# Chunks 1 to 3 of an adapter leave token layout by block transposes and DMA instead of TensorE

### Which function is being tuned?

```python
x = x + layernorm(x + relu(x @ w1 + b1) @ w2 + b2) * gamma + beta   # L0; w1: 256x64, w2: 64x256, by sequence
x = x + gate_e * expert_ffn(x) + gate_s * shared_ffn(x)             # L1: 256 -> 1024 (gate, up) -> 256, twice
x = x + x @ W[subject] + b                                          # L2: 256x256
x = x + concat(ffn(x) @ W2, ffn(x) @ We[subject])                   # L3: 256 -> 1024 -> 192 + 64
```

### What does the change do?

Chunks 1 to 3 no longer use TensorE to leave token layout. VectorE transposes each chunk's z in 32x32 blocks into the memory of chunk 0's z (`l0_flip_blocks`), and 16 DMAs on SyncE's queue carry the blocks to their places in the chunk's own z (`spread_blocks`: 32 partitions, eight pieces of 128 bytes each). `l0_finish` then reads z from SBUF rather than PSUM. A block transpose of chunk 2 or 3 waits until the 16 DMAs of the chunk before have landed. Chunk 3's adapter products move to steps 5 and 6 from steps 11 and 12, and its norm to steps 7 to 13; the finishes of chunks 1 and 2 come at steps 11 and 12 instead of 8 and 10. The way of chunk 0 stays.

```diff
...
 ROW = 128
+Q = 32
+NQ = P // Q
 TPB = NT // KB
...
-        l0_h_ps = [ps[:, n, 0:TPB * P] for n in (0, 4, 6, 5)]
+        l0_h_ps = [ps[:, n, 0:TPB * P] for n in (0, 4, 6, 6)]
         l0_first = [ps[:, n, 0:D] for n in (2, 3, 6, 7)]
-        l0_a_ps = [[ps[:, n], ps[:, m]] for n, m in ((2, 3), (5, 4), (6, 7), (4, 5))]
-        l0_t_ps = [ps[:, n:n + KB, :] for n in (0, 6, 4, 4)]
+        l0_a_ps = [[ps[:, n], ps[:, m]] for n, m in ((2, 3), (5, 4), (6, 7), (6, 7))]
+        l0_t_ps = ps[:, 0:KB, :]
+        blocks = z[:, 0].rearrange("p n d -> p (n d)").rearrange("p (q m t) -> p q m t", q=NQ, t=Q)
+        turned = [z[:, c].rearrange("p n (k t) -> p (n k) t", k=KB) for c in range(NC)]
...
         l0_norm, l0_t, l0_x1 = (sem("l0_" + n) for n in ("norm", "t", "x1"))
+        l0_flip = sem("l0_flip")
+        turn_landed = [sem(f"turn_landed{c}") for c in range(NC)]
         first_a, first_x = sem("first_a"), sem("first_x")
...
+            def load_piece(q, source):
+                sp.wait_ge(pieces_split, q - SLOTS + 1)
+                sp.dma_start(raw[:, q % SLOTS, 0:source.shape[-1]], source).then_inc(raw_landed[q % SLOTS], 16)
+            def spread_blocks(c):
+                sp.wait_ge(l0_flip, c)
+                for a in range(NQ):
+                    for q in range(NQ):
+                        sp.dma_start(turned[c][q * Q:(q + 1) * Q, :, a * Q:(a + 1) * Q],
+                                     blocks[a * Q:(a + 1) * Q, q]
+                                     ).then_inc(turn_landed[c], 16)
...
             load_pieces(Q_S, NF, rows(l1_s))
+            spread_blocks(1)
             load_l2(Q_L2A, 0)
-            load_pieces(Q_L3, NF, rows(l3_w))
+            spread_blocks(2)
+            for j in range(SLOTS):
+                load_piece(Q_L3 + j, rows(l3_w)(j))
+                if j == SLOTS - 2:
+                    spread_blocks(3)
+            load_pieces(Q_L3, NF, rows(l3_w), first=SLOTS)
             load_we(Q_WE0, 0)
...
                 if c == 3:
-                    pe.wait_ge(l0_x1, KB * 3)
+                    pe.wait_ge(l0_z, KB * 2)
                 for k in range(KB):
...
-            def l0_turn(c, between=()):
-                if c == 1:
-                    pe.wait_ge(l0_z, KB * 2)
-                if c == 2:
-                    pe.wait_ge(e_saved, 1)
+            def first_turn(between):
                 for n in range(NT):
-                    pe.wait_ge(l0_norm, NT * c + n + 1)
+                    pe.wait_ge(l0_norm, n + 1)
                     for k in range(KB):
-                        mm = pe.transpose(l0_t_ps[c][:, k, n * P:(n + 1) * P], z[:, c, n, k * P:(k + 1) * P], ident[:])
+                        mm = pe.transpose(l0_t_ps[:, k, n * P:(n + 1) * P], z[:, 0, n, k * P:(k + 1) * P], ident[:])
                         if n == NT - 1:
...
-            WOVEN = {0: [(l0_adapted, 1, range(TPB, NT))], 3: [(l0_adapted_pair, 2)], NF - 1: [(l0_turn, 1)],
-                     NF + 2: [(l0_turn, 2)], NF + 3: [(l0_hidden, 3)], NF + 4: [(l0_adapted_pair, 3)]}
+            WOVEN = {0: [(l0_adapted, 1, range(TPB, NT))], 3: [(l0_adapted_pair, 2)],
+                     5: [(l0_hidden, 3)], 6: [(l0_adapted_pair, 3)]}
...
             keep_busy(2)
-            l0_turn(0, between=range(TPB))
+            first_turn(between=range(TPB))
             l0_hidden(2)
...
                 if is_chunk(i, 0) and s == NF:
-                    pe.wait_ge(l0_x1, KB * 2)
+                    pe.wait_ge(l0_z, KB * 3)
                 if is_chunk(i, 1) and s == 0:
                     pe.wait_ge(e_saved, 1)
-                    pe.wait_ge(l0_x1, KB * NC)
                 if not is_chunk(i, 0) and s == NF:
...
                     l1_up(1, s, 0)
-                    if s == 0:
-                        l0_turn(3)
                     if s < LAG:
...
                      2: [(upper_half, 5), (l0_add_beta, 2)], 3: [(upper_half, 6)], 4: [(upper_half, 7)],
-                     5: [(upper_half, Q_S)], 6: [(l0_deviation, 1), (l0_deviation, 2), (upper_half, Q_S + 1)],
-                     NF + 3: [(l0_relu_pair, 3), (upper_half, Q_S + 6)], NF + 4: [(upper_half, Q_S + 7), (l0_add_beta, 3)],
-                     S1 - 2: [(l0_deviation, 3)]}
+                     5: [(upper_half, Q_S), (l0_relu_pair, 3)], 6: [(l0_deviation, 1), (l0_deviation, 2), (upper_half, Q_S + 1)],
+                     NF + 3: [(upper_half, Q_S + 6), (l0_deviation, 3)], NF + 4: [(upper_half, Q_S + 7)]}
             WOVEN.update({s: [(upper_half, Q_S + s - 5)] for s in range(NF - 1, NF + 3)})
+            WOVEN[NF].append((l0_add_beta, 3))
...
+            def first_finish():
+                dve.wait_ge(l0_xb, 1)
+                for k in range(KB):
+                    dve.wait_ge(l0_t, k + 1)
+                    dve.scalar_tensor_tensor(xs[:, 0, k], l0_t_ps[:, k], l0c[:, 0, L0_GAMMA + k:L0_GAMMA + k + 1],
+                                             xs[:, 0, k], ALU.mult, ALU.add).then_inc(l0_x1, 1)
+            def l0_flip_blocks(c):
+                dve.wait_ge(l0_norm, NT * (c + 1))
+                if c == 1:
+                    dve.wait_ge(l0_t, KB)
+                else:
+                    dve.wait_ge(turn_landed[c - 1], 16 * NQ * NQ)
+                dve.transpose(blocks.rearrange("p q m t -> p m q t"),
+                              z[:, c].rearrange("p n (k q t) -> p (n k) q t", k=KB, t=Q)).then_inc(l0_flip, 1)
...
                 dve.wait_ge(l0_xb, c + 1)
+                dve.wait_ge(turn_landed[c], 16 * NQ * NQ)
                 for k in range(KB):
-                    dve.wait_ge(l0_t, KB * c + k + 1)
-                    dve.scalar_tensor_tensor(xs[:, c, k], l0_t_ps[c][:, k],
-                                             l0c[:, c // CPB, L0_GAMMA + k:L0_GAMMA + k + 1], xs[:, c, k],
-                                             ALU.mult, ALU.add).then_inc(l0_x1, 1)
+                    dve.scalar_tensor_tensor(
+                        xs[:, c, k].rearrange("p (n t) -> p n t", n=NT), z[:, c, :, k * P:(k + 1) * P],
+                        l0c[:, c // CPB, L0_GAMMA + k:L0_GAMMA + k + 1],
+                        xs[:, c, k].rearrange("p (n t) -> p n t", n=NT),
+                        ALU.mult, ALU.add).then_inc(l0_x1, 1)
...
                                       ALU.subtract, ALU.mult).then_inc(l0_norm, 1)
-            l0_finish(0)
+            first_finish()
             for k in range(KB):
...
                            5: [(l0_tile_stats, 2, 0)], 6: [(l0_tile_stats, 2, 1), (l0_moments, 2)],
-                           NF + 5: [(l0_add, 3, 0)], S1 - 2: [(l0_tile_stats, 3, 1)]}
+                           NF - 1: [(l0_flip_blocks, 1)], NF: [(l0_add, 3, 1)], NF + 2: [(l0_flip_blocks, 2)],
+                           NF + 3: [(l0_moments, 3)], NF + 6: [(l0_flip_blocks, 3)]}
             WOVEN = {0: [(l0_add, 1, 1)], 2: [(l0_moments, 1)], 4: [(l0_add, 2, 1)],
-                     NF - 2: [(l0_normalize, 1)], NF - 1: [(l0_normalize, 2)], NF: [(l0_finish, 1)],
-                     NF + 2: [(l0_finish, 2)], NF + 5: [(l0_add, 3, 1), (l0_tile_stats, 3, 0)],
-                     S1 - 2: [(l0_moments, 3)], S1 - 1: [(l0_normalize, 3)]}
+                     NF - 2: [(l0_normalize, 1)], NF - 1: [(l0_add, 3, 0)], NF: [(l0_tile_stats, 3, 0)],
+                     NF + 1: [(l0_normalize, 2)], NF + 2: [(l0_tile_stats, 3, 1)], NF + 3: [(l0_finish, 1)],
+                     NF + 4: [(l0_finish, 2)], NF + 5: [(l0_normalize, 3)]}
...
```

### Where does the old version spend its time?

How to read it: one execution, slowest core, us unless ns; L and a number is a source line. 1 busy time by engine, 2 the same in 40 slices (tenths; PEclk the granted TensorE clock), 3 DMA queues, 4 the chain that set the end, 5 groups by cost and what they waited for, 6 DMA issues and landing times.

```text
span 387.0 us, 4802 instructions
## 1 busy us (share of the span) xinstructions
PE 381.4 (99%) x1712; PEld 312.4 (81%) x1712; DVE 197.8 (51%) x310; ACT 171.2 (44%) x257; POOL 107.7 (28%) x78
## 2 busy tenths in 40 slices
PE   8999999999999999999999999999999999999996
PEld 6687787787888888888888888888888888888884
DVE  2864774365957566475433233585533332345522
ACT  3784745562254333554323432574333243454542
POOL 0575533744980999702000000500200000000000
PEclk9999999999999999999999999999999999999999
DMA  6965223100340222000100000000100000000101
GB/s 217 352 206 191 85 81 91 49 24 26 98 132 30 84 81 56 1 0 17 39 0 2 0 0 2 0 0 3 55 0 2 0 0 2 0 0 2 54 0 54
DMA packets 10455, 19.69 MB, mean 51 GB/s; under 512 B 3650, under 2 KB 4802, under 8 KB 10434
## 3 DMA queue, kind: packets, MB, share of 16 engines
q1 hardware_dynamic: 10288, 18.89, 15.0%
q10 hardware_dynamic: 146, 0.52, 0.4%
HBM read 17.31 MB, written 2.10 MB: 50 GB/s over the span
## 4 chain that ended last, share of the span: by engine, by line
PE 95%; DVE 1%; SPq 1%; DMA 1%; issue 1%; ACT 0%; DVEq 0%
PE ps L384 30%; PE ps L386 30%; PE ps L385 30%; PE ps L452 1%; PE ps L398 1%; DVE z L799 1%; SPq L239 1%; DMA l0c<-l_c 1%; PE ps L438 1%; PE ps L427 0%; PE ps L421 0%; PE ps L486 0%; PE ps L411 0%; PE ps L492 0%; PE ps L487 0%
## 5 line engine op out<-in xcount | busy, mean ns | idle before, releaser
L849 DVE TENSOR_TENSOR hid<-ps,hid 128x512 f32<-128x512 f32 x64 | 44.2, 690 | 92.4 <-PE ps L386 82.3
L713 ACT ACTIVATE hh<-hid 128x512 fp32r<-128x512 f32 x64 | 40.5, 632 | 97.9 <-DVE hid L849 97.9
L857 DVE TENSOR_TENSOR hl<-hid,hh 128x512 fp32r<-128x512 f32 x64 | 55.1, 861 | 35.9 <-ACT hh L713 35.4
L709 ACT ACTIVATE hid<-ps 128x512 f32<-128x512 f32 x64 | 38.1, 596 | 53.0 <-PE ps L386 51.6
L951 DVE TENSOR_TENSOR hl<-hid,hh 128x512 fp32r<-128x512 f32 x32 | 23.3, 727 | 38.8 <-ACT hh L743 38.8
L384 PE MATMUL ps<-x1h,eh 128*128 128x512 f32 x96 | 37.6, 392 | 0.0
L736 ACT ACTIVATE hid<-ps,l3b 128x512 f32<-128x512 f32 x32 | 22.1, 690 | 34.8 <-PE ps L386 33.4
L386 PE MATMUL ps<-x1l,eh 128*128 128x512 f32 x96 | 37.4, 390 | 0.0
L385 PE MATMUL ps<-x1h,el 128*128 128x512 f32 x96 | 37.4, 390 | 0.0
L385 PE MATMUL ps<-x1h,sl 128*128 128x512 f32 x96 | 37.4, 390 | 0.0
L386 PE MATMUL ps<-x1l,sh 128*128 128x512 f32 x96 | 37.4, 390 | 0.0
(11 more groups left out here) (137 smaller groups left out, 762.5 us busy)
## 6 DMA issues: line engine op xcount, KB each, us to landing
raw<-l_e SPq DMA_DIRECT2D x16, 384.0 KB, 3.1
raw<-l_s SPq DMA_DIRECT2D x8, 384.0 KB, 3.0
out<-xs SPq DMA_DIRECT2D x8, 256.0 KB, 2.1
raw<-l_w SPq DMA_DIRECT2D x8, 224.0 KB, 2.4
xs<-x SPq DMA_DIRECT2D x3, 512.0 KB, 5.2
z<-x_tok SPq DMA_DIRECT2D x3, 512.0 KB, 7.1
xs<-x ACTq DMA_DIRECT2D x1, 512.0 KB, 3.3
g0s<-g SPq DMA_DIRECT2D x1, 512.0 KB, 6.3
```

Source lines behind the costliest of these rows:

```text
L709: act.activation(hid[:, s % 2], up[s % 2][:, 0], ACT.Gelu_apprx_tanh).then_inc(l1_gelu, 1)
L713: act.activation(hh[:, slot(i, s)], hid[:, s % 2], ACT.Copy).then_inc(l1_hi, 1)
L849: dve.tensor_tensor(hid[:, s % 2], up[s % 2][:, 1], hid[:, s % 2], ALU.mult).then_inc(l1_mul, 1)
L857: dve.tensor_tensor(hl[:, slot(i, s)], hid[:, s % 2], hh[:, slot(i, s)].bitcast(F32), ALU.subtract).then_inc(l1_split, 1)
```

### How long did it take before?

| | |
|---|---|
| time, median of 3 runs | 388.86 us (388.69 to 388.92) |
| profiled execution, its own time | 389.12 us |
| span of the profiled execution | 387.0 us |
| TensorE busy | 381.4 us (99% of the span) |
| VectorE busy | 197.8 us (51%) |
| ScalarE busy | 171.2 us (44%) |
| GpSimd busy | 107.7 us (28%) |
| granted TensorE clock | 0.9 or more of full speed in all 40 slices |
| share of TensorE in the chain that ended last | 95% |

### What was expected?

TensorE was taken to bound the kernel, busy for 99% of the span and 95% of the chain of waits. The sum was 388.9 - 3.5 + 0.4 = 385.8 us, with 384.6 to 390.5 us holding it 8 times in 10.

### Did it help?

The edit cost 2.6% of the run time.

The kernel became slower: 399.92 us, median of 4 runs (399.5 to 400.13), against 388.89 us before; the ratio is 1.0264, with a 95% interval of 1.0238 to 1.029. That is 11.0 us more where 3.1 us less was forecast.

The account below looks back on a forecast made before the run.

Parts of the forecast that it names:

- the size of the round trip: Chunk 1's 16 DMAs on SyncE's queue: a set of 4,096 pieces of 128 bytes takes 6 to 8 us.
- The forecast's way to the slower side: Small pieces between SBUF partitions take 14 us a set, TensorE halts about 7 us, time near 393 us; slower: 0.25.
- a stall at chunk 1's set alone: TensorE's down product after step 12's up products waits for step 10's lower half: at most a microsecond, 0.4 us in the sum.
- The saving: Three sets of eight transposes leave TensorE's queue, 1.16 us each, giving 3.5 us.

### Why was the prediction wrong?

**The main cause of the 11.0 us is the number of DMA issues, in a round trip that VectorE waits for ahead of TensorE's work.** Each chunk's blocks leave in 16 DMAs issued one after the other on SyncE's queue, 0.66 us each, 10.57 us in all; with the landing of the last (1.9 us) a round trip takes 12.0 us. VectorE waits for it in order, 8.0 us ahead of chunk 2's block transpose, 3.0 us and 7.3 us ahead of the finishes of chunks 2 and 3 (the additions of z to xs), and the multiplications and lower halves behind these waits are what TensorE needs next. With the DMAs and their waits left out the kernel took 387.53 us instead of 399.92 us; with 4 issues a set for the same pieces and bytes, each piece staying on its partition, 389.33 us; with 16 issues but an eighth of the pieces, still 398.25 us. With all 48 DMAs and only VectorE's waits moved to later steps it took 390.19 us, so the DMAs cost little where nothing that TensorE needs stands behind the wait.

**The step that failed: the size of the round trip.** It was put at 6 to 8 us, from the landing times of bulk loads, with the excess scaled by the number of pieces, and so at a stall of 0.4 us. Those loads are one DMA each, so their landing time holds one issue only; the 15 further issues were in no term. Rows of the kernel before would have put the trip at 7.4 to 9.3 us (an estimate: its weight loads and its stores hold SyncE's queue for 0.33 to 0.40 us each, sixteen of them make 5.3 to 6.4 us, and one landing takes 2.1 to 2.9 us). The rest of the 12.0 us those rows do not hold: an issue of the new DMAs, between SBUF partitions, holds the queue for 0.61 us, and why it is longer is not shown. The forecast's way to the slower side also rested on the pieces, which the run with an eighth of them refutes; its 14 us a set came near the 12.0 us by luck.

**The forecast also had a stall at chunk 1's set alone.** TensorE was said to need that set's blocks by 64 to 65 us, 7 us after the issue, which erred on the safe side: it ran on until 68.9 us and lost 2.64 us at this place, although the blocks landed at 69.6 us. What made the loss large was in no term of the sum: the same trip twice more (3.18 and 2.71 us), two gaps behind the work that VectorE and ScalarE had to make up (3.1 us), and in the profiled execution 1.6 us at the lower clock.

**The saving held, nearly in size.** Three sets of eight TensorE transposes at 1.16 us were to give 3.5 us; in the trace of before the sets took 1.19, 0.80 and 1.16 us, 3.15 us in all, so one set had been read for all three. With the DMAs left out and one VectorE operation moved by a step, so that TensorE had no gap left, the kernel took 385.26 us against 389.24 us, 4.0 us less; the profiled executions of the two differ by 3.1 us (386.0 and 389.12 us). What the medians show beyond that is not explained.

**A term that was missing: chunk 3's layer norm on VectorE.** The forecast put the three block transposes at nothing, and that held: the run of 385.26 us has all three, and TensorE has no gap. But the change also moves chunk 3's norm to earlier steps, and no term priced that. With the DMAs left out, 1.56 us of TensorE's time still went before the first products of chunk 1's layer 1 (step 16; a step of layer 1 lasts some 4 us), since the multiplication of step 14 stood behind chunk 3's normalize, now in step 13; beside GpSimd's splits its four operations took 4.69 us, against 1.38 us in the kernel before, where GpSimd was idle at that time. Moving it one step later brought 387.53 us down to 385.26 us.

The change also made the finishes slower. Before, they read PSUM and one SBUF tensor, and the pair took 1.41 us although GpSimd worked at the time (VectorE's timeline, then GpSimd's, of the kernel before):

```profile
55.23 1.41 DVE L807 SCALAR_TENSOR_TENSOR xs<-ps,l0c,xs 128x512 f32<-128x512 f32 x2
```

```profile
55.52 1.85 POOL L306 TENSOR_TENSOR sl<-raw,sh 128x768 f32 x1 [3.31 <-ACT sh L673]
```

After, with both tensors in SBUF, chunk 1's pair took 3.00 us at 74.04 us, beside a GpSimd operation of 2.16 us that began at 74.33 us, and chunk 3's 1.41 us at 104.63 us, with GpSimd idle until 106.40 us. The Trainium skill, on the page "SBUF — State Buffer", section "Who interferes with whom", states that a VectorE instruction with two SBUF inputs contends with a GpSimd instruction that reads SBUF, while one with at most one SBUF input outside the two-port modes does not; these rows agree.

The Trainium skill, on the page "DMA: Bandwidth & Descriptors", section "Issuing engines are not separate DMA queues", calls the sequencer's time to initiate a DMA usually small relative to the DMA itself. Here the trace shows it otherwise for a row of small DMAs: 0.61 us of issue stands against 1.9 us from issue to landing, and sixteen issues in a row (10.57 us) take over five times one landing.

What is left open: with all 48 DMAs but the waits moved to later steps the kernel took 390.19 us, with one TensorE gap of 2.35 us at 127.4 us in its profiled execution that no other run's had; that GpSimd's later splitting of layer 3's weights causes it was read from the trace and not tried alone. Nor was a kernel tried that has both the later waits and the later normalize.

### What carries over to other kernels?

Cost a chain of small DMAs on one queue as issues times the time that one issue holds the queue, plus one landing, and read the issue time from the queue's own timeline and from a DMA of the same kind, not from the landing of a bulk load: here a load held the queue for 0.33 us and a DMA between partitions for 0.61 us. A wait on an in-order engine is safe only if the trip ends before the other engines run out of what stands behind that wait: with the same 48 DMAs, moving VectorE's waits from 6 to 12 us behind the starts of the block transposes to 14 to 21 us behind them brought 399.92 us down to 390.19 us. When work moves from PSUM to SBUF operands on VectorE, or to a step in which GpSimd is busy, take the longer duration from a row that has GpSimd beside it.

### What did the runs show of the hardware that was not expected?

- The time for which an issue on SyncE's queue holds it hardly depends on the pieces: medians of 0.59 us with 32 pieces of 128 bytes (one of eight), 0.61 us with 256 over 32 partitions, and 0.69 us with 1,024 over 128 partitions, all from SBUF to SBUF. The loads of layer 1's weights and the stores of the result held it for 0.33 and 0.34 us in the kernel before (medians). The Trainium skill, on the page "Perfetto Trace Analysis", section "What 'DMA-bound' means", says that large descriptors are what matters when the issuing sequencer is the limit. No run here made the pieces larger; an eighth of them took only 4% off a set's time on the queue, and a quarter of the DMAs for the same pieces took 71% off it, so here the number of DMAs mattered.
- The 32x32 block transpose of a 128x1024 float32 tile took VectorE 1.23 us.
- After gaps of 2 to 3 us TensorE's granted clock fell in some places to its lower level for about 3 us (0.54 at 107.8 to 111.3 us), and not in others (after the gap of 3.18 us at 82.5 us it was 1.00 at 85.9 to 89.5 us).
